# A Perceiver-style layer on one core: context blocks turned between the Q products, K's last chunk behind the first probability transposes, the mixer's small inputs loaded as rows

## The chip, the cores and the metric

One core of a Trainium2 chip runs the whole program. The metric is the device time of one execution in microseconds (us). TensorE is written PE below, VectorE DVE, ScalarE ACT, GpSimd POOL and SyncE SP.

## What is computed

The layer has three parts: cross attention, a state-space mixer and a mixture of experts. The change touches the first and the first small block of the second.

```python
# x: (2, 128, 1024), ctx_1024: (2, 2048, 512), all f32
text = layernorm(x)
q = text @ Wq            # 16 heads of 128
k = ctx @ Wk             # 8 heads of 128, each shared by two Q heads
v = ctx @ Wv
attn = softmax(where(mask, q @ k.T / sqrt(128), -inf))
x = x + (attn @ v) @ Wo
# mixer: proj = layernorm(x) @ in_proj_w.T, a causal convolution of 4 taps (conv_w, conv_b),
# a scan over 64 heads (A_log, dt_bias, D), a gated norm (norm_w), out_proj_w
...
# mixture of experts: gate, 16 experts, one shared expert
```

## The kernel before

Every f32 product is made as three products of split operands: ACT copies an operand to a rounded high part (`hi_...`), DVE or POOL subtracts it from the original for the low part (`lo_...`, `split_...`), and `split3` (lines 70 to 72) issues high by high, high by low and low by high. A 128x128 block is turned on PE by a transpose against the identity into a PSUM bank, from which ACT and DVE take the two parts.

All orders are written out by hand: each engine has one list of work in `attention_block`, and semaphores tie them together. SP issues every DMA from one list, and a wait in that list holds all that follows. A DMA of a 128-row tile of Wq, Wk or Wv has rows of 512 bytes.

- **Start (batch 0).** SP loads eight context tiles (`load_ctx`, two blocks each, into four slots of `q_all`), and x after the second. PE turns the 16 context blocks (`turn_ctx`, line 678, banks `J`) in groups of four with K's four chunks for head 0 between (`project_k`), then the normalised x (line 818). `project_q` follows for 16 units of 24 products each, then `project_v` for two heads in 8 fills. Wq tiles come through four slots (`load_wq`), and their split parts through three.
- **Heads.** There are 16 heads (8 for each batch), taken in 8 pairs. For the first of a pair PE runs `scores` (24 products of 512 columns), all four chunks of K of the second head, and `weigh_values`: three groups of probabilities are turned (`turn_probs`, line 759), and then 8 groups of 6 products of 256 columns (called PV here), each followed by the turning of a later group. ACT's `hi_p` and DVE's `lo_p` split each turned group. For the second of a pair, PE runs `scores` with the first half of `project_out` between, two chunks of K of the next head, the rest of `project_out`, two chunks of K, and `weigh_values`. ACT's list has `hi_k`, `hi_q`, `hi_wv` and `hi_wo` ahead of this `hi_p`. Then `project_v` for the next pair.
- **Batch change (head 7 to head 8, p = 3).** PE turns the 16 context blocks of batch 1 between `scores(7)` and `weigh_values(7)`, from two slots that SP may fill once head 7's q is split (`q_lo`). K of head 8 comes after it. DVE makes the new mask (`ready_mask(1)`) after the 8 value fills.
- **Mixer's small inputs.** `load_mixer_vectors` (lines 889 to 896) issues seven DMAs from the attention's SP list, after the Wq loads. `conv_b`, `norm_w` and `D` go straight into columns, one element of 4 bytes at a time. `mixer_head_block` uses them some 750 us later.

```python
for p in range(PAIRS_OF_HEADS):          # PE's list, before
    first, second, after = 2 * p, 2 * p + 1, 2 * p + 2
    scores(first)
    project_k(second)
    weigh_values(first)
    scores(second, between=lambda: project_out(first, 0))
```

Of the kernel before, what the change touches and what calls it, by code (L numbers as in the profile page):

```python
# [149 lines left out]
def attention_block(nc, sem, x, ctx_in, mask, Wq, Wk, Wv, Wo, t, a, load_quietly):  # L150
# [7 lines left out]
    UNITS = 2 * KVH  # L158
    x_in = sem("x_in")
# [27 lines left out]
    def ctx_slot(b, i):  # L187
        return i % 4 if b == 0 else i % 2

    def ctx_rows(n):  # L190
        return a.q_all[:, n // 2, (n % 2) * KVH:(n % 2 + 1) * KVH, :].rearrange("p h s -> p (h s)")
# [20 lines left out]

    def k_bank(h, c):
        return (A if h % KVH == 0 else J)[c % 2]

    with nc.Block() as block:
        @block.sync
        def _(sp):
            def load_ctx(b, i):
                n = ctx_slot(b, i)  # L220
                if b == 0 and i >= 4:
                    sp.wait_ge(ctx_turned, 2 * (i - 4) + 2)
                elif b and i < 2:
                    sp.wait_ge(q_lo, KVH)
                elif b:
                    sp.wait_ge(ctx_turned, SB + 2 * (i - 2) + 2)
                src = ctx_in[b, i * 2 * P:(i + 1) * 2 * P, :].rearrange("(r p) c -> p r c", p=P)
                sp.dma_start(ctx_rows(n).rearrange("p (r c) -> p r c", r=2), src).then_inc(ctx_loaded[n], 16)
# [55 lines left out]
            load_quietly(sp)  # L284
# [57 lines left out]
        def _(act):  # L342
            def hi_ctx(b, i):
                act.wait_ge(ctx_turned, SB * b + i + 1)
                act.activation(a.ctx_hi[:, :, i * P:(i + 1) * P], J[i % 2][:, :].rearrange("p (c s) -> p c s", c=KC),
# [59 lines left out]
            def hi_p(h):  # L405
                for r in range(GR):
                    act.wait_ge(pt_filled, GR * h + r + 1)
                    act.activation(a.pt_hi[:, r % 3, :], A[r % 3][:, :], ACT.Copy).then_inc(pt_hi, 1)
                    if r == 6:
                        act.wait_ge(rb_filled, h + 1)  # L410
                        act.activation(a.rb[:, :], J[0][:, 0:2 * SEQ], ACT.Copy).then_inc(rb_read, 1)

# [16 lines left out]
            hi_wk(0)  # L429
            for c in range(CH):  # L430
                for i in range(4 * c, 4 * c + 4):
                    hi_ctx(0, i)
                if c == 0:
                    for b in range(BATCH):
                        act.wait_ge(ln_var, b + 1)
# [14 lines left out]
            for u in range(UNITS):  # L450
# [3 lines left out]
                if u == 8:  # L454
                    hi_wv(1)
# [1560 lines left out]
```

## Time and profile before

| | us |
|---|---|
| median of 3 runs | 2186.22 (2184.96 to 2187.71) |
| the profiled execution, its own time | 2185.53 |
| its span | 2183.7 |
| mean granted TensorE clock | 0.969 |

The span is the time from the first to the last instruction in the trace; the profiled execution's own time is 1.8 us longer, and stands 0.7 us below the median. Times in rows are us from the span's start. Attention lasts to about 834 us of it, the mixer and the experts take the rest.

### The profile page before, as it was taken

The numbers are of one execution on the slowest core, as the hardware profiler recorded it, in microseconds if no ns is written. First come the engines' busy times: TensorE is split into PE (matmuls) and PEld (weight loads), VectorE is DVE, ScalarE is ACT, GpSimd is POOL, SyncE is SP. The second block draws the span as 40 slices with busy tenths as digits, with TensorE's granted clock in tenths as the row PEclk, the third lists the DMA queues.
The fourth block names the chain that finished last, engine by engine and source line by source line (L and its number), as shares of the span: only waits on it lengthen the run. The fifth ranks groups of instructions, "written<-read, shape, count | busy, mean of one in ns | idle before, by whom it ended". The sixth has DMA issues, their size and how long they took to land. (4 is left out here: it accounts for less than half of the span.)

```text
span 2183.7 us, 36953 instructions
## 1 busy us (share of the span) xinstructions
PE 2011.6 (92%) x13426; PEld 1834.1 (84%) x13426; DVE 1330.1 (61%) x2392; ACT 881.5 (40%) x1334; POOL 920.4 (42%) x508
## 2 busy tenths in 40 slices
PE   5979999988999995799999978999999999999998
PEld 4968888878878874787888867999999999999998
DVE  4433434444353445799999966666666666666664
ACT  3333434433343443343343334444444444444443
POOL 0002111201221210566666634666666666666664
PEclk9989999989999997899999998999999999999999
DMA  5601011120111102445445429999999999999990
GB/s 167 131 16 49 30 39 35 54 82 25 49 35 35 33 26 73 125 122 134 119 119 134 113 45 200 208 207 191 183 182 196 183 179 188 191 183 185 184 191 20
DMA packets 351893, 254.21 MB, mean 116 GB/s; under 512 B 69056, under 2 KB 342464, under 8 KB 351744
## 3 DMA queue, kind: packets, MB, share of 16 engines
q1 hardware_dynamic: 351744, 252.23, 55.8%
q8 instruction: 93, 1.52, 0.3%
q14 instruction: 56, 0.46, 0.1%
HBM read 251.12 MB, written 1.05 MB: 115 GB/s over the span
## 5 line engine op out<-in xcount | busy, mean ns | idle before, releaser
L1649 POOL TENSOR_TENSOR f_w_lo<-f_wt,f_w_hi 128x1024 fp32r<-128x1024 f32 x198 | 540.6, 2730 | 326.4 <-ACT f_w_hi L1666 326.4
L70 PE MATMUL bank<-t_xn_hi,f_w_hi 128*128 128x256 f32 x1584 | 448.6, 283 | 2.3 <-DVE f_w_lo L1718 1.7
L71 PE MATMUL bank<-t_xn_lo,f_w_hi 128*128 128x256 f32 x1584 | 448.7, 283 | 0.0
L72 PE MATMUL bank<-t_xn_hi,f_w_lo 128*128 128x256 f32 x1584 | 446.6, 282 | 0.0
L1666 ACT ACTIVATE f_w_hi<-f_wt 128x1024 fp32r<-128x1024 f32 x297 | 313.7, 1056 | 77.9 <-DVE f_wt L1704 77.6
L70 PEld LDWEIGHTS bank<-t_xn_hi,f_w_hi 128*128 128x128 f32 x1584 | 298.0, 188 | 7.2 <-DVE f_w_lo L1718 2.4
L71 PEld LDWEIGHTS bank<-t_xn_lo,f_w_hi 128*128 128x128 f32 x1584 | 298.7, 189 | 3.7
L72 PEld LDWEIGHTS bank<-t_xn_hi,f_w_lo 128*128 128x128 f32 x1584 | 301.8, 191 | 0.0
L1704 DVE STREAM_TRANSPOSE f_wt<-f_nat 128x512 f32<-128x512 f32 x396 | 245.9, 678 | 9.0 <-PEq L1403 9.0
L1724 DVE TENSOR_TENSOR f_sgc<-bank,comb 128x256 f32<-128x256 f32 x99 | 42.0, 424 | 275.4 <-ACT bank L1673 271.1
L322 POOL TENSOR_TENSOR a_w_lo<-a_w_nat,a_w_hi 128x1024 fp32r<-128x1024 f32 x31 | 74.1, 2392 | 283.2 <-ACT a_w_hi L369 283.2
L1673 ACT ACTIVATE bank<-bank 128x256 f32<-128x256 f32 x99 | 36.4, 368 | 350.9 <-PE bank L72 350.9
L70 PE MATMUL bank<-t_xn_hi,m_w_hi 128*128 128x256 f32 (+1 forms) x536 | 155.8, 291 | 1.9 <-DVE m_w_lo L1234 1.9
L72 PE MATMUL bank<-f_w_hi,f_a_lo 128*128 128x512 f32 x396 | 156.0, 394 | 0.0
L71 PE MATMUL bank<-f_w_lo,f_a_hi 128*128 128x512 f32 x396 | 155.8, 393 | 0.0
L70 PE MATMUL bank<-f_w_hi,f_a_hi 128*128 128x512 f32 x396 | 154.3, 390 | 0.0
L72 PE MATMUL bank<-t_xn_hi,m_w_lo 128*128 128x256 f32 (+1 forms) x536 | 152.5, 285 | 0.0
L71 PE MATMUL bank<-t_xn_lo,m_w_hi 128*128 128x256 f32 (+1 forms) x536 | 152.2, 284 | 0.0
L72 PE MATMUL bank<-a_wv_hi,a_ctx_lo 128*128 128x256 f32 x512 | 145.0, 283 | 0.0
L70 PE MATMUL bank<-a_wv_hi,a_ctx_hi 128*128 128x256 f32 x512 | 145.0, 283 | 0.0
L71 PE MATMUL bank<-a_wv_lo,a_ctx_hi 128*128 128x256 f32 x512 | 144.9, 283 | 0.0
L310 POOL TENSOR_TENSOR a_wk_lo<-a_kv_nat,a_wk_hi 128x512 fp32r<-128x512 f32 x16 | 20.7, 1291 | 259.4 <-ACT a_wk_hi L353 259.1
(277 smaller groups left out, 4863.3 us busy)
## 6 DMA issues: line engine op xcount, KB each, us to landing
f_nat<-in_L_ffn_w SPq DMA_DIRECT2D x352, 256.0 KB, 6.6
m_nat<-in_L_attn_in_proj_w SPq DMA_DIRECT2D x256, 128.0 KB, 3.2
f_nat_c<-in_L_ffn_w SPq DMA_DIRECT2D x64, 512.0 KB, 11.5
a_w_nat<-in_L_xattn_Wo SPq DMA_DIRECT2D x32, 512.0 KB, 3.3
m_nat_c<-in_L_attn_out_proj_w SPq DMA_DIRECT2D x32, 512.0 KB, 5.1
f_nat_c<-in_L_ffn_w SPq DMA_DIRECT2D x32, 384.0 KB, 8.4
f_nat<-in_L_ffn_shared_w SPq DMA_DIRECT2D x44, 256.0 KB, 10.0
a_q_all<-in_ctx SPq DMA_DIRECT2D x16, 512.0 KB, 4.0
```

Of the source, the lines that this page charges most:

```text
L70: pe.matmul(out, sh, mh, start=first and i == 0, stop=False)
L71: pe.matmul(out, sh, ml, start=False, stop=False)
L72: mm = pe.matmul(out, sl, mh, start=False, stop=last and i == n - 1)
L310: pool.tensor_tensor(a.wk_lo[:, :, :], a.kv_nat[:, 0, :, :], a.wk_hi[:, :, :].bitcast(F32), ALU.subtract).then_inc(wk_lo, 1)
L322: pool.tensor_tensor(wo_split(u, False), a.w_nat[:, :], wo_split(u, True).bitcast(F32), ALU.subtract).then_inc(wo_lo, 1)
L1649: pool.tensor_tensor(f.w_lo[:, at.par, w, :], f.wt[:, at.par, w, :], f.w_hi[:, at.par, w, :].bitcast(F32), ALU.subtract).then_inc(lo_done, 1)
L1666: act.activation(f.w_hi[:, at.par, w, :], f.wt[:, at.par, w, :], ACT.Copy).then_inc(hi_done, 1)
L1673: act.activation(silu_of(at), GBK[at.par][:, 0:TOK], ACT.Silu).then_inc(silu_done, 1)
L1704: ins = dve.transpose(to[:, 2 * e:2 * e + 2], f.nat[:, at.slot, n:n + 2, :].rearrange("p c (k h) -> p c k h", k=KD))
L1724: dve.tensor_tensor(f.sgc[:, at.par, :], silu_of(at), share, ALU.mult).then_inc(weighted, 1)
```

## The change

Five things are done.

1. **Start.** x is loaded first. Context tiles go to `kv_nat` and `w_nat`, two slots in place of four. Only four blocks are turned ahead of the normalised x, two more ahead of each of the Q units 0 to 5 (banks `A`), and K's chunks for head 0 follow the Q units 8 to 11. Wk and Wv of the first heads are loaded after the last context block is turned. ACT and DVE follow in their lists.
2. **Heads.** `turn_probs` 0 and 1, K's last chunk, `turn_probs` 2, then PV. ACT and DVE split the first two groups ahead of the chunk's parts. For the second head of a pair, `hi_wv` moves behind `hi_p` 3, and `hi_wo` behind all of `hi_p`. In the last pair `project_out(first, 1)` stands in the chunk's place.
3. **Batch change.** Three context blocks of batch 1 are turned inside `weigh_values(6)`, behind PV groups 2, 3 and 4; eleven between `scores(7)` and `weigh_values(7)`; two behind head 7's `turn_probs` 1.
4. **Mask.** `ready_mask(1)` moves from after fill 7 to after fill 2.
5. **Mixer's inputs.** `conv_w`, `conv_b` and `norm_w` are loaded as rows of 512 and 2048 bytes, and `D` as rows of 64 values, six DMAs behind the head tiles of the mixer. `mixer_head_block` turns them with six transposes and takes them from bank 6 with five short DVE operations; two operations of DVE's list at its end go.

```diff
             def load_ctx(b, i):
-                n = ctx_slot(b, i)
-                if b == 0 and i >= 4:
-                    sp.wait_ge(ctx_turned, 2 * (i - 4) + 2)
-                elif b and i < 2:
+                if i >= 2:
+                    sp.wait_ge(ctx_turned, SB * b + 2 * (i - 2) + 2)
+                elif b:
                     sp.wait_ge(q_lo, KVH)
...
-            for i in range(2):
-                load_ctx(0, i)
-            load_wk(0)
             for b in range(BATCH):
                 sp.dma_start(t.x_res[:, b, :], x[b]).then_inc(x_in, 16)
-            for i in range(2, 2 * CH):
+            load_ctx(0, 0)
+            load_ctx(0, 1)
+            load_wq(0)
+            load_ctx(0, 2)
+            load_wq(1)
+            load_ctx(0, 3)
+            load_wq(2)
+            load_wq(3)
+            load_mask(0)
+            for i in range(4, 2 * CH):
                 load_ctx(0, i)
-            load_wq(0)
-            load_wq(1)
-            load_mask(0)
+                load_wq(i)
+            load_wq(8)
+            sp.wait_ge(ctx_turned, SB)
+            load_wk(0)
             load_wv(0)
-            for u in range(2, UNITS):
+            load_wq(9)
+            load_wv(1)
+            for u in range(10, UNITS):
                 load_wq(u)
-                if u == 7:
-                    load_wv(1)
-                    load_wk(1)
+            load_wk(1)
             load_wo(0)
             load_mask(1)
             load_wv(2)
-            load_quietly(sp)
...
ACT:
             for u in range(UNITS):
-                if u + 3 < UNITS:
-                    hi_wq(u + 3)
+                if u + 2 < UNITS:
+                    hi_wq(u + 2)
+                if u < 6:
+                    hi_ctx(0, 4 + 2 * u)
+                    hi_ctx(0, 5 + 2 * u)
                 copy_q(u)
-                if u == 8:
+                if u == 7:
+                    hi_wk(0)
+                    hi_wv(0)
+                if 8 <= u < 8 + CH:
+                    hi_k(0, (u - 8,))
+                if u == 10:
                     hi_wv(1)
...
-                hi_k(second)
+                hi_k(second, range(3))
+                hi_p(first, range(2))
+                hi_k(second, (3,))
                 hi_q(second)
-                hi_p(first)
+                hi_p(first, range(2, GR), after == KVH)
...
                 elif after < HEADS:
-                    hi_k(after)
+                    hi_k(after, range(3))
+                    hi_p(second, range(2))
+                    hi_k(after, (3,))
+                else:
+                    hi_p(second, range(2))
                 hi_q(after)
+                hi_p(second, range(2, 4))
                 hi_wv(after + 1)
+                hi_p(second, range(4, GR))
                 hi_wo(2 * second)
-                hi_p(second)
                 hi_ot(second)
...
PE:
-            def weigh_values(h):
+            def weigh_values(h, between=None, turning=False):
                 pe.wait_ge(v_lo, FILLS * (h // 2 + 1))
-                for r in range(3):
+                for r in range(2):
                     turn_probs(h, r)
+                if between is not None:
+                    between()
+                turn_probs(h, 2)
...
                     if r + 3 < GR:
                         turn_probs(h, r + 3)
+                    if turning and 2 <= r < EARLY_TURNS:
+                        turn_ctx(1, r - 2)
...
             for u in range(UNITS):
+                if u < 6:
+                    turn_ctx(0, 4 + 2 * u)
+                    turn_ctx(0, 5 + 2 * u)
                 project_q(u)
+                if 8 <= u < 8 + CH:
+                    project_k(0, (u - 8,))
...
                 scores(first)
-                project_k(second)
-                weigh_values(first)
+                project_k(second, range(3))
+                weigh_values(first, between=lambda: project_k(second, (3,)), turning=after == KVH)
                 scores(second, between=lambda: project_out(first, 0))
                 if after == KVH:
-                    for i in range(SB):
+                    for i in range(EARLY_TURNS - 2, SB - 2):
                         turn_ctx(1, i)
                         if i == 8:
                             project_out(first, 1)
+                    weigh_values(second, between=lambda: [turn_ctx(1, i) for i in range(SB - 2, SB)])
+                    project_k(after)
                 elif after < HEADS:
                     project_k(after, range(2))
                     project_out(first, 1)
-                    project_k(after, range(2, CH))
+                    project_k(after, (2,))
+                    weigh_values(second, between=lambda: project_k(after, (3,)))
                 else:
-                    project_out(first, 1)
-                weigh_values(second)
...
+                    weigh_values(second, between=lambda: project_out(first, 1))
...
mixer_head_block, PE:
+            pe.wait_ge(m.vectors_loaded, 16 * 6)
+            pe.transpose(t.bank[6][:, 0:XB], m.vec_rows[0:XB, 0:P], t.ident[0:XB, 0:XB])
+            for k in range(5):
...
+                mm = pe.transpose(t.bank[6][:, at:at + XB + 2], rows, t.ident[0:XB + 2, 0:XB + 2])
+            mm.then_inc(vectors_turned, 1)
```

`EARLY_TURNS` is 5. After the change SP issues the six loads of the mixer's vectors in the layernorm block that follows attention, right behind the three head tiles.

## Rows read from the trace of the kernel before

**Rows 1.** The page, part 1: busy time, share and count of each engine.
```profile
PE 2011.6 (92%) x13426; PEld 1834.1 (84%) x13426; DVE 1330.1 (61%) x2392; ACT 881.5 (40%) x1334; POOL 920.4 (42%) x508
```

**Rows 2.** Waits of PE: waiter, releaser, us in total, times, longest.
```profile
PE bank L70 <- DVE a_pt_lo L566: 30.1, 32, 2.5
```

**Rows 3.** Windows of five stages: stretch, length, busy us of each engine, PEclk, DMA, GB/s.
```profile
0.00:49.91 49.91, 27.58 (x128) 22.46 (x129) 21.39 (x37) 18.69 (x31) 3.31 (x14) 0.95 0.47 156
49.91:98.52 48.61, 48.61 (x384) 48.61 (x385) 22.21 (x18) 20.16 (x31) 3.33 (x2) 0.94 0.78 174
121.56:142.80 21.24, 7.09 (x26) 5.43 (x25) 5.39 (x16) 3.95 (x4) 1.34 (x1) 0.68 0.14 38
224.43:230.24 5.81, 5.81 (x27) 4.36 (x26) 4.91 (x16) 2.03 (x2) 1.34 (x1) 1.00 0.29 90
508.25:520.58 12.33, 8.07 (x26) 6.11 (x25) 9.62 (x19) 2.69 (x3) 1.33 (x1) 0.72 0.13 43
```

**Rows 4.** Groups of instructions in the first 50 us, forms apart.
```profile
L678 PE MATMUL bank<-t_ident,a_q_all 128*128 128x128 f32 x64 | 12.3, 350 | 18.7 <-DVE a_ctx_lo L503 11.7 <-DMA a_q_all<-in_ctx 7.0
L503 DVE TENSOR_TENSOR a_ctx_lo<-bank,a_ctx_hi 128x512 fp32r<-128x512 f32 x16 | 10.5, 686 | 13.7 <-ACT a_ctx_hi L345 13.7
L345 ACT ACTIVATE a_ctx_hi<-bank 128x512 fp32r<-128x512 f32 x16 | 9.1, 594 | 7.8 <-PE bank L678 7.8
...
L508 DVE TENSOR_TENSOR a_v_lo<-a_p,a_v_hi 128x1024 fp32r<-128x1024 f32 x2 | 2.4, 1220 | 0.3 <-ACT a_v_hi L375 0.3
```

**Rows 5.** Timeline of PE in the start: start, us, line, count, idle before.
```profile
7.01 1.97 PE L678 MATMUL bank<-t_ident,a_q_all 128*128 128x128 f32 x8 [7.01 <-DMA a_q_all<-in_ctx]
...
26.07 1.03 PE L678 MATMUL bank<-t_ident,a_q_all 128*128 128x128 f32 x8
```

**Rows 6.** DMA issues of the whole run: count, KB each, median us to landing.
```profile
a_q_all<-in_ctx SPq DMA_DIRECT2D x16, 512.0 KB, 4.0
a_p<-in_L_xattn_Wq SPq DMA_DIRECT2D x16, 512.0 KB, 5.0
...
t_x_res<-in_x SPq DMA_DIRECT2D x2, 512.0 KB, 7.2
...
t_dcol<-in_L_attn_D SPq DMA_DIRECT2D x2, 8.0 KB, 32.2
```

**Rows 7.** Timeline of PE inside scores(0).
```profile
137.94 0.79 PE L70 MATMUL bank<-a_k_hi,a_q_hi 128*128 128x512 f32 x1 [14.15 <-issue]
```

**Rows 8.** DMA queues from 100 to 134 us: packets, MB, share of 16 engines.
```profile
q1 hardware_dynamic: 3603, 0.01, 4.6%
```

**Rows 9.** DMA queues from 134 to 138 us, in the same columns.
```profile
q8 instruction: 1, 0.02, 1.5%
```

**Rows 10.** Windows: PV of heads 1 and 3; context phase; same columns as rows 3.
```profile
188.16:198.64 10.48, 10.20 (x70) 9.94 (x71) 4.50 (x7) 3.37 (x7) 1.38 (x1) 0.84 0.24 77
275.66:284.59 8.93, 8.67 (x70) 8.41 (x71) 4.50 (x7) 3.37 (x7) 1.38 (x1) 1.00 0.28 88
...
432.94:462.62 29.68, 18.80 (x84) 15.33 (x82) 14.14 (x29) 14.93 (x25) 4.58 (x3) 0.65 0.40 125
```

**Rows 11.** Timeline of PE: first PV product of heads 3 and 12.
```profile
275.66 0.36 PE L70 MATMUL bank<-a_pt_hi,a_v_hi 128*128 128x256 f32 x1 [2.45 <-DVE a_pt_lo L566]
...
707.56 0.36 PE L70 MATMUL bank<-a_pt_hi,a_v_hi 128*128 128x256 f32 x1 [1.13 <-DVE a_pt_lo L566]
```

**Rows 12.** Timeline of SP around the batch change.
```profile
416.44 0.89 SPq L228 DMA_DIRECT2D a_q_all<-in_ctx  x2
```

**Rows 13.** Timeline of PE: scores(8), last Wo product, first head tile.
```profile
514.74 0.80 PE L70 MATMUL bank<-a_k_hi,a_q_hi 128*128 128x512 f32 x1 [4.26 <-DVE a_chunkmax L540]
...
831.02 0.50 PE L70 MATMUL bank<-a_wv_hi,a_ot_hi 128*128 128x512 f32 x1 [1.22 <-POOL a_wv_lo L322]
...
844.62 1.75 PE L1026 MATMUL bank<-t_ident,m_head_nat 128*128 128x128 f32 x7 [2.77 <-ACT m_head_nat L937]
```

**Rows 14.** The page, part 5: POOL's subtraction for Wo.
```profile
L322 POOL TENSOR_TENSOR a_w_lo<-a_w_nat,a_w_hi 128x1024 fp32r<-128x1024 f32 x31 | 74.1, 2392 | 283.2 <-ACT a_w_hi L369 283.2
```

More of the change, by code:

```diff
@@ L158, in attention_block @@
     UNITS = 2 * KVH
+    EARLY_TURNS = 5
     x_in = sem("x_in")
@@ L403, in softmax, with hi_p @@
                                scale=SCALE, accum_out=a.psum[:, j:j + 1]).then_inc(exp_done, 1)
-            def hi_p(h):
-                for r in range(GR):
+            def hi_p(h, groups, turning=False):
+                for r in groups:
                     act.wait_ge(pt_filled, GR * h + r + 1)
@@ L427, in v_steps @@
                         hi_wo(4 * p)
[L429 to L435, printed above, removed]
-                        act.activation(t.std[:, b:b + 1], t.meanvar[:, b, 1:2], ACT.Sqrt,
-                                       bias=t.eps[:, 0:1]).then_inc(ln_std, 1)
-                else:
-                    hi_k(0, (c - 1,))
-            hi_k(0, (CH - 1,))
+            act.wait_ge(ln_chain, 1)
+            act.activation(a.psum[:, 0:1], t.eps[:, 0:1], ACT.Sqrt)
+            for b in range(BATCH):
+                act.wait_ge(ln_var, b + 1)
+                act.activation(t.std[:, b:b + 1], t.meanvar[:, b, 1:2], ACT.Sqrt, bias=t.eps[:, 0:1]).then_inc(ln_std, 1)
+            for i in range(4):
+                hi_ctx(0, i)
             hi_wq(0)
@@ L561, in inverse_sum, with lo_p @@
                                       None, ALU.mult).then_inc(diag_ready, 1)
-            def lo_p(h):
-                for r in range(GR):
+            def lo_p(h, groups, turning=False):
+                for r in groups:
                     dve.wait_ge(pt_hi, GR * h + r + 1)
@@ L627, in _ @@
                 inverse_sum(first)
-                lo_k(second, range(2, CH))
+                lo_k(second, (2,))
+                lo_p(first, range(2))
+                lo_k(second, (3,))
                 lo_q(second)
-                lo_p(first)
+                lo_p(first, range(2, GR), after == KVH)
                 scale_out(first)
@@ L633, in _ @@
                 if after == KVH:
-                    for i in range(2):
+                    for i in range(EARLY_TURNS - 2, SB - 2):
                         lo_ctx(1, i)
                     inverse_sum(second)
-                    for i in range(2, SB):
+                    lo_p(second, range(2))
+                    for i in range(SB - 2, SB):
                         lo_ctx(1, i)
@@ L641, in _ @@
                     inverse_sum(second)
-                    lo_k(after, range(2, CH))
+                    lo_k(after, (2,))
+                    lo_p(second, range(2))
+                    lo_k(after, (3,))
                 else:
                     inverse_sum(second)
+                    lo_p(second, range(2))
                 lo_q(after)
-                lo_p(second)
+                lo_p(second, range(2, GR))
                 scale_out(second)
@@ L655, in _ @@
                             lo_ot(second)
+                        if f == 2 and after == KVH:
+                            ready_mask(1)
                         if f == 5 and after == KVH:
                             add_out(0)
-                    if after == KVH:
-                        ready_mask(1)
                 else:
@@ L966, in _ @@
             c = Chain(dve, chain)
+            dve.wait_ge(vectors_turned, 1)
+            columns = t.bank[6][:, 0:XB + 5 * (XB + 2)]
+            dve.tensor_scalar(m.normw[:, :], columns[:, 0:XB], 0.5, None, ALU.mult).then_inc(vectors_ready, 1)
+            dve.tensor_copy(m.convb[:, :], columns[:, XB:2 * XB + 2]).then_inc(vectors_ready, 1)
+            dve.tensor_copy(m.convw[:, :, :], columns[:, 2 * XB + 2:].rearrange("p (k i) -> p i k", k=4)).then_inc(vectors_ready, 1)
+            for j in range(2):
+                half = slice(j * HP, (j + 1) * HP)
+                dve.tensor_scalar(m.dcol[half, :], m.drow[half, :].rearrange("p (i two) -> p two i", two=2)[:, j, :], 0.5, None,
+                                  ALU.mult).then_inc(vectors_ready, 1)
+            dve.wait_ge(vectors_ready, 5)
             for q in range(5):
```

153 lines of the change are left out of this document (77 added, 76 removed).

## Prediction

> **What bounds the kernel now.** The page first: PE is busy for 92% of the span [rows 1], so what can be won is what PE waits for, and what it does at half clock. The table of waits comes next: the largest wait of PE that the change touches is for the low parts of the turned probabilities, 30.1 us in 32 waits [rows 2]. The windows then show where the rest lies. Before the first Q product PE passes 49.91 us and is busy for 27.58 of them; the 16 Q units after it run without a hole, at 48.61 us [rows 3]. The same 24 products of `scores` take 5.81 us for head 2, but 21.24 us for head 0 and 12.33 us for head 8 [rows 3]: two single holes, with half clock behind each. The rows of the single instructions say what ended each hole. In the mixer and the experts the change moves almost nothing, so I carry them over as they are.
>
> **The start.** The 16 blocks are turned in groups that wait for each other: 18.7 us idle before line 678 in all, 11.7 of it for `a_ctx_lo` and 7.0 for the first landing [rows 4]. After the change only four blocks stand ahead of x. What DVE has to do before Q 0 sets the new start: it worked 21.39 us in the first stretch [rows 3], from which 12 context blocks and 4 chunks of K, 16 operations of 0.69 us (11.0 us), move behind Q 0 [rows 4] (a chunk has the same form), so 10.4 us stay. They begin when x has landed. The first load is issued at about 3.3 us as the first instruction of SP; a tile of the same size needs 4.0 us, and x, behind three others, needed 7.2 [rows 6]. That bounds the landing by 7.3 and 10.5; x is two tiles and first in line, so I take 9. If DVE never waited, Q 0 would start at 19.4. It does wait, for blocks that ACT copies in 0.59 us and PE turns in 1.0 us each (eight transposes in 1.97) [rows 4, 5], twice for a pair: I take 3 us, and 22 us for the start of Q 0. Bounds are 19 and 26.
> Ten blocks then lie between Q units at full clock, 8 transposes in 1.03 us [rows 5], so 5.1 us, and K's 48 products of 512 columns, at 5.81 / 24 = 0.242 us, take 11.6. Before, Q 0 began at 49.9; now the same Q work ends as if it had begun at 22 + 5.1 + 11.6 = 38.7. Gain 11.2 us, between 7 and 14.
> The feed has to hold for that. Context, Wk and Wv move into this stretch, and each Wq load waits for the low part of the unit four before it. A Wq tile lands 5.0 us after its issue [rows 6], and a unit with its two turns lasts 3.0 + 1.0 us. Four slots give it three units, 12 us, so I cost it at nothing. The tightest place is Wq 10: SP issues it only once Wv 0 is split, about 4 us after Q 7. With 5.0 us of landing and 1.2 us on DVE it is ready some 11.5 us after Q 7, and two Q units and two chunks of K (6 + 6 us) cover it with half a microsecond to spare. If that cover goes, ACT stands at `hi_wq(10)` with `copy_q(8)` and `hi_k(0, 0)` behind it, and PE waits for both.
> A trace row bears on the moved transposes: they ran at 1.97 us for eight ahead of the first products, and at 1.03 us right behind K's products [rows 5], so it is the company that set their pace. The Trainium skill (TensorE: Matmul & The Clock Gate, Part 4: PE-mode transpose) says that the fast clock does not engage for transposes, as they don't count as PE work in the same way. By that page the ten moved blocks would cost 5 us more and the start would gain 6; by the row they cost 5.1. The row measures this kernel, and I follow it.
>
> **The small inputs.** PE stops inside `scores(0)` for 14.15 us with nothing that the profile shows to wait for [rows 7]. From 100 to 134 us the data queue moves 3603 packets but 0.01 MB, on 4.6% of the engines, which is less than one engine of 16 [rows 8]: the elements of `D`, whose two loads take 32.2 us to land [rows 6]. It is the only queue that moves anything in that time; no instruction packet comes. One comes between 134 and 138 us [rows 9], and PE goes on at 137.94. I read it as PE's own code, held up behind one engine's elements. With rows of 512 bytes and more this goes, and so does the half clock behind it: 21.24 - 5.81 = 15.4 us. Upper bound 15.4, lower bound nothing, if the code was late for another reason.
> What is added in the mixer's head: six issues by SP behind the head tiles (about 0.5 us each as the two of [rows 12], so 3 us), six transposes of 34 rows, five short DVE operations. PE waits there until 844.62 for ACT in any case, 2.77 us [rows 13], some 10 us after attention's end; issues of 3 us and a landing of 4.0 [rows 6] fit before. Cost nothing, 1.5 us if the landing is late. Two DVE operations leave the end of that block, at most 0.3 us of gain, not counted.
>
> **The heads.** The first PV product waits 1.13 us in the first head of a pair and 2.45 in the second [rows 11]; there ACT had `hi_q`, `hi_wv` and `hi_wo` ahead of `hi_p`. Now K's last chunk (12 x 0.242 = 2.9 us) lies between turn 1 and PV, and ACT and DVE need 0.59 + 0.69 = 1.3 us for a turned group [rows 4] (the same form). Both waits fall to nothing. The chunk also used to cover the exponentials; three chunks are 8.7 us and the two exponentials end some 4 us after `scores`, so that cover holds. Seven first heads (without head 6) give 7.9 us, six second heads (without 7 and 15) 14.7. Three of those six (heads 1, 5, 9) ran PV at a granted clock of 0.84, 10.48 us against 8.93 [rows 10]: with the hole the half clock goes too, 4.7 us. Sum 27.3, lower bound 18 if a third of the waits and the clock stay.
> The order of ACT has a price in the last pair. `hi_wo(30)` used to run ahead of `hi_p`; behind it, it ends at about PV's end. Then POOL 2.4 us [rows 14], load of Wo 31 about 4 (it can't start before, since one buffer holds it) [rows 6], ACT 1.2 (twice 0.59 for twice the size), POOL 2.4: the last product starts 9 to 10 us after PV's end. Before, it started at 831.02 [rows 13], 4.3 us after. Loss 5, of which the hidden `project_out` gives back the 1 us before PV and 1.7 us of its own wait: loss 2.3, at most 5. In other pairs 15 us of value fills lie in between.
>
> **The batch change.** From the end of `scores(7)` to the first PV product is 29.68 us, at granted clock 0.65 [rows 10]. Eleven blocks stay there. Tiles 2 to 7 still wait for SP, which stands at Wo 14 until 2.6 us after `scores(7)`, and land in steps; I work out 23 us, a gain of 6.5. But the three early turns hurt `weigh_values(6)`. In ACT's and DVE's lists each context block stands ahead of the group that PV needs next, so each costs ACT's two copies and DVE's two subtractions, about 2.0 us of wait beside 0.5 of work: 7.6. And the first tile isn't there: its load was issued at 416.44 [rows 12], behind `q_lo(7)`, which now comes after K's last chunk. With 4.0 us to land [rows 6] PE waits 1.8 us more for it. Less 1.0 for the hole ahead of PV: 8.4. Net loss 2, from a gain of 3 to a loss of 6.
>
> **The mask.** DVE makes it in the hole ahead of `scores(8)`, 4.26 us [rows 13]. After fill 2 two banks and a `project_out` cover it: the next low part of V is done about when the fill after next needs it. Gain 12.33 - 5.81 = 6.5, lower bound 3.
>
> **Sum.** 11.2 + 15.4 + 27.3 + 6.5 - 2.3 - 2 = 56.1. The profiled execution has 2185.5, so 2129.4; it stands 0.7 below the median of the runs: 2130.1 us, 2.6% less.
>
> **Rivals.**
> *The code fetch stays late.* By the Trainium skill (DMA: Bandwidth & Descriptors, Queues, rings and completion order) each DMA engine goes round robin between the rows that have work, packet by packet, so a backlog in one row would not hold another row's fetch for long. Here that would mean that PE's hole in `scores(0)` has another cause and stays: 2130.1 + 15.4 = 2145.5. Against it: no instruction packet in 34 us, and PE's restart right behind the first [rows 8, 9]. Chance 0.1.
> *The Q stretch is bound by its loads.* It moved 174 GB/s at a DMA share of 0.78 [rows 3], and now has 3 MB more to move in 16 us more. If the share goes to 1 and units wait, I lose at most what the start gains: 2130 + 9 = 2139. Chance 0.13.
> *Head 6 and the tail cost more.* Loss 6 and 5 at the two places, and clock with it: 2137. Chance 0.13.
> *Slower than before.* The Q units fall into lockstep with SP's list: if each load of Wq were issued only when the unit before it ends, a unit would last 5.0 + 1.2 + 1.2 = 7.4 us (ACT's copy as twice the 0.59 of half its size, DVE's as its row [rows 4]) in place of 3.0, and 16 of them 70 us more: 2130 + 70 = 2200. It decides the sign from 3.5 us of wait per unit on. Four slots speak against it. Chance 0.03.
> *The forecast,* 0.61, with 2122 to 2136 for itself.
>
> **How the numbers follow.** The range takes in the fetch rival and the load rival at the upper end, and the gain bounds of the start and the batch change at the lower (3 + 5 us, and 2 of tail): 2119 to 2146. About 0.2% is what a measurement of this kernel can tell from no change. Faster 0.96, same 0.01, slower 0.03.
>
> **What the new profile would show.** Q 0 starts near 22 us, and the Q stretch lasts near 65. `scores(0)` and `scores(8)` last 5.8 each. PV's waits for `a_pt_lo` fall from 30.1 to below 12, most of them in head 6. A wait of about 2 us for `a_q_all` stands in head 6. The last product of Wo waits for POOL for 5 us or more. The head block starts as before. The forecast is wrong if PE waits for Wq's parts, or if 14 us without a releaser turn up elsewhere.

## The result, and the profile of the changed kernel

| | before | after |
|---|---|---|
| median of 4 runs each, us | 2186.66 (2184.96 to 2187.71) | 2114.63 (2111.87 to 2117.88) |
| ratio, 95% interval | | 0.9672 (0.9655 to 0.9689) |
| profiled execution, its own time | 2185.53 | 2117.88 |
| span | 2183.7 | 2116.2 |
| mean granted TensorE clock | 0.969 | 0.969 |

The change makes the kernel 3.3% faster: 72.0 us by the medians, 67.7 us between the two profiled executions (the one of after was the slowest of its four). The forecast was 2130.1 us, 2119 to 2146. It missed by 15.5 us, and the result lies 4.4 us below the lower end of the range.

The page and the table of waits of the changed kernel, the first against [rows 1], the second (waiter, releaser, us in total, times, longest) against [rows 2]:

```profile
PE 1981.9 (94%) x13432; PEld 1808.8 (85%) x13432; DVE 1327.5 (63%) x2395; ACT 880.8 (42%) x1335; POOL 920.8 (44%) x508
```

```profile
PE bank L705 <- DMA a_w_nat<-in_ctx: 10.9, 1, 10.9
PE bank L705 <- DMA a_q_all<-in_ctx: 10.8, 4, 6.9
PE bank L70 <- DVE a_pt_lo L586: 8.4, 18, 2.0
...
PE bank L70 <- POOL a_wv_lo L328: 3.9, 1, 3.9
```

PV's waits for the low parts fell from 30.1 to 8.4 us. The waits for batch 1's context tiles in `q_all` are 10.8 us, 6.9 of it at one place. PE is also busy for 30 us less than before although it runs six instructions more. A removed wait can explain that only where half clock went with it; the experts, at full clock in both kernels, hold 17 of the 30 (below).

The windows, in the columns of [rows 3], are: ahead of Q 0; the Q units; the first value fills; `scores(0)`; `weigh_values(6)`; from `scores(7)` to the first PV product; `scores(8)`:

```profile
0.00:20.86 20.86, 7.00 (x41) 6.36 (x41) 11.07 (x21) 8.30 (x14) 2.04 (x13) 1.00 0.69 222
20.86:82.74 61.88, 60.90 (x473) 58.29 (x474) 32.11 (x34) 28.71 (x48) 4.00 (x3) 1.00 0.64 185
82.74:105.84 23.10, 23.10 (x195) 23.10 (x194) 5.26 (x8) 7.93 (x13) 2.44 (x2) 1.00 0.04 13
105.84:111.65 5.81, 5.81 (x26) 4.36 (x25) 4.99 (x16) 2.12 (x2) 1.26 (x1) 1.00 0.23 90
369.82:392.04 22.22, 15.24 (x85) 13.81 (x83) 6.78 (x11) 5.80 (x12) 0.00 (x0) 0.69 0.14 47
399.27:424.62 25.35, 14.04 (x69) 11.59 (x67) 9.84 (x21) 10.51 (x18) 2.35 (x1) 0.66 0.44 145
471.13:476.94 5.81, 5.81 (x27) 4.37 (x25) 4.90 (x16) 2.02 (x2) 1.35 (x1) 1.00 0.29 90
```

Both single holes of [rows 3] are gone: `scores(0)` and `scores(8)` last 5.81 us. From 85 to 118 us the elements are gone from the queues: the data queue moves 0.79 MB in 672 packets, and two instruction packets come, where [rows 8] had none from 100 to 134 us:

```profile
q1 hardware_dynamic: 672, 0.79, 6.8%
q8 instruction: 2, 0.03, 0.4%
```

The stages side by side, from the starts of PE's instructions in the two timelines (us, gain positive):

| Stage | forecast | measured |
|---|---|---|
| start, to the first value fill (98.52 to 82.74) | 11.2 | 15.8 |
| `scores(0)` | 15.4 | 15.4 |
| six pairs without batch change (5.6, 3.8, 5.5, 5.6, 3.9, 3.9) | 26.2 | 28.3 |
| pair of the batch change (110.4 to 119.3) | -2 | -8.9 |
| `scores(8)` | 6.5 | 6.5 |
| last pair and last Wo product | -1.2 | -4.9 |
| start of the mixer's layernorm on PE (838.18 to 785.86) | 56.1 | 52.3 |
| from there to the first `f_a` product | 0 | -2.3 |
| experts, from there to the last `f_a` product | 0 | 17.5 |

(The forecast's 27.3 for the heads holds 1.1 for the last pair's first head, which stands in the last pair's row here.) Attention came out within 4 us of the forecast; the miss is the last row. The -2.3 is no price of the new head block: from the layernorm to the mixer's first zeroing product the seven profiles with the old block have 32.9 to 35.7 us, and eight with the new one 32.6 to 35.3. The profile of before was at the low end, and that of after at 35.1.

The experts are not touched by the change, and the granted clock is full in both. Their rows in the groups with forms apart (busy, mean ns | idle before) and the rows of `f_a_hi` (durations, first and last start), before:

```profile
L71 PE MATMUL bank<-t_xn_lo,f_w_hi 128*128 128x256 f32 x1584 | 448.7, 283 | 0.0
```

```profile
L70 PE MATMUL bank<-f_w_hi,f_a_hi x396: 387/389/401, 1344.4 to 2177.1; 128*128 128x512 f32 x198
```

and after:

```profile
L71 PE MATMUL bank<-t_xn_lo,f_w_hi 128*128 128x256 f32 x1584 | 443.0, 280 | 0.0
```

```profile
L70 PE MATMUL bank<-f_w_hi,f_a_hi x396: 389/390/398, 1294.4 to 2109.6; 128*128 128x512 f32 x198
```

832.7 us became 815.2. Each 256-column product of `xn` with an expert's weights is 3 ns shorter. From start to start, the 4559 steps in this stretch from one such product to the next add up to 547.8 us before and 532.2 after, that is 120.2 and 116.7 ns each: 15.6 us of the 17.5. The 1089 steps between two 512-column products add up to 251.1 and 249.2 us (230.6 and 228.8 ns each), which is the other 1.9. The products of the value fills stayed 120.0 ns apart.

### The profile page after: what moved, and what is told of

Its sections match the earlier page's. It is cut to its first block and busy times, and to the rows that moved or that the text cites. A ratio compares the mean times of both kernels' runs of the same rounds, so it can differ in the third digit from the quotient of the medians.

```text
span 2116.2 us, 36981 instructions
## 1 busy us (share of the span) xinstructions
PE 1981.9 (94%) x13432; PEld 1808.8 (85%) x13432; DVE 1327.5 (63%) x2395; ACT 880.8 (42%) x1335; POOL 920.8 (44%) x508
## 5 line engine op out<-in xcount | busy, mean ns | idle before, releaser
L70 PE MATMUL bank<-t_xn_hi,f_w_hi 128*128 128x256 f32 x1584 | 443.6, 280 | 2.2 <-DVE f_w_lo L1764 1.7
L71 PE MATMUL bank<-t_xn_lo,f_w_hi 128*128 128x256 f32 x1584 | 443.0, 280 | 0.0
L316 POOL TENSOR_TENSOR a_wk_lo<-a_kv_nat,a_wk_hi 128x512 fp32r<-128x512 f32 x16 | 20.9, 1304 | 278.3 <-ACT a_wk_hi L359 278.1
```

The lines of the kernel that those rows point to most:

```text
L70: pe.matmul(out, sh, mh, start=first and i == 0, stop=False)
L71: pe.matmul(out, sh, ml, start=False, stop=False)
L316: pool.tensor_tensor(a.wk_lo[:, :, :], a.kv_nat[:, 0, :, :], a.wk_hi[:, :, :].bitcast(F32), ALU.subtract).then_inc(wk_lo, 1)
```

## The experiments

Ratios are against the kernel before, run on the same chip in turns. "Distance" means: SBUF address of the stationary operand (the second name in a PE row) minus that of the moving operand (the first), modulo 128 bytes. The addresses are worked out from the order and the sizes of the tensors in the two programs, each begun at a multiple of 32 bytes, which is what makes the removed ones 1472. In the kernel before, `f_w` minus `t_xn` is 32; the change removes 1472 bytes of permanent tensors behind `xn`, which makes it 96.

### 1. The changed kernel with its tensors where they were

```diff
+        t.pad = sb("pad", [P, 368])      # behind the permanent tensors; never used
```

> The changed kernel with one unused tensor of 1472 bytes per partition at the end of the permanent ones, so that every tensor of the attention, the mixer's weights and the experts lies at the SBUF address that it had in the kernel before; code and order are those of the changed kernel. Theory A (the addresses set the spacing of the products): the 256-column products of the experts go back from 116.8 to 120.1 ns, the experts' item from 8.35 to 8.53 us, and with the 384 Q products and the mixer the time rises by 17 to 25 us, to about 2135. Theory B (something else in the changed program, such as where its code lies or what its transfers do, set the spacing): 2114.6, spacing 116.8 ns.

Measured: 2132.53 us, 0.9774 (0.9753 to 0.9794), against 0.9672 without the pad: 1.0%, 22 us. The gain of the experts is gone to the tenth of a microsecond (832.7 us again), and attention still gains 51.3:

```profile
L71 PE MATMUL bank<-t_xn_lo,f_w_hi 128*128 128x256 f32 x1584 | 448.7, 283 | 0.0
```

```profile
L70 PE MATMUL bank<-f_w_hi,f_a_hi x396: 387/389/393, 1294.4 to 2127.1; 128*128 128x512 f32 x198
```

Theory A holds. The stages that the two profiles show account for 17.5 us in the experts and 1.0 in the attention; by the medians, which were taken on two chips, the difference is 17.9. This run is also what the forecast was about, the change without a shift of addresses. Its median is 2.4 us above the forecast, but the kernel before ran in 2181.6 us on that chip. The ratio gives a gain of 49 us (45 to 54), where the forecast had 56.1: 7 us less, still inside the stated range.

### 2. The kernel before with 64, 32 and 96 bytes of padding

```diff
+        t.pad = sb("pad", [P, 16])       # 16: 64 bytes; 8: 32 bytes; 24: 96 bytes
```

> The kernel before with an unused tensor of 64 bytes per partition at the end of the permanent ones: all later tensors lie 64 bytes higher, which modulo 512 is the shift that the change made (1472 bytes lower). Theory A: the spacing of the 256-column products falls to 116.8 ns, and the time to about 2163 to 2168. Theory B: 2186.7. A third way is that a shift helps, but only one that is the same modulo more than 512 bytes: then the time stays at 2186.7 although the padded changed kernel of the same set is slower.

> As the run with 64 bytes, but 32. Theory A with a period of 128 bytes or more would give either spacing; if the spacing depends only on the address modulo 64, this run is fast or slow in its own way and the one with 64 stays at 2186.7. I expect no gain, 2186, if 64 bytes give the gain.

> The kernel before with 96 unused bytes at the end of the permanent tensors: the distance of the experts' weights from xn, modulo 128, is 0 (it is 32 in the kernel before, spacing 120; 64 in the run with 32 bytes, some 118; 96 with 64 bytes, 116.8). Theory C (only 96, and half-way 64, are fast; the fills with 0 and 32 are slow): 0 is slow, ratio 1.000. Theory D (whatever differs from 32 is fast): ratio 0.992.

Measured: 64 bytes (distance 96) 2165.8 us, 0.9916 (0.9888 to 0.9944); 32 bytes (distance 64) 2174.11, 0.9961 (0.9948 to 0.9974); 96 bytes (distance 0) 2183.46, 0.9987 (0.9976 to 0.9998). One unused tensor of 64 bytes gives 0.8% and changes neither an instruction nor the order. The 32-byte run gained where I expected nothing. The row of the same group with 64 bytes, and then with 96:

```profile
L71 PE MATMUL bank<-t_xn_lo,f_w_hi 128*128 128x256 f32 x1584 | 442.7, 279 | 0.0
```

```profile
L71 PE MATMUL bank<-t_xn_lo,f_w_hi 128*128 128x256 f32 x1584 | 449.3, 284 | 0.0
```

The experts' stretch, 832.7 us at distance 32, lasts 815.4 at 96, 821.6 at 64 and 830.0 at 0. So distances 96 and, for the most part, 64 are fast, 32 and 0 slow (theory C, which was set down after the 32-byte run). The Q products show the same in these runs: 116.7 ns apart at 96, 117.8 at 64, 120.0 at 0 and 32.

### 3. Distance or address, and which stage

```diff
-        t.xn_hi = sb("xn_hi", [P, KD, TOK], F32R)
+        t.pad = sb("pad", [P, 16])       # front: xn shifts too
+        t.xn_hi = sb("xn_hi", [P, KD, TOK], F32R)
...
+            f.pad = sb("pad", [P, 16])   # the other run: only f.w_hi and what lies behind it
             f.w_hi = sb("w_hi", [P, 2, 3, DM], F32R)
```

> The kernel before with the 64 unused bytes ahead of xn_hi in place of behind the permanent tensors: now the moving operand xn of the products shifts by the same 64 bytes as the weights. The run with the pad behind gave 0.9916. Theory A1 (the distance between the two operands modulo 128 bytes counts): the distance is that of the kernel before, so spacing 120 ns and ratio 1.000. Theory A2 (the address of the weights alone counts): spacing 116.8 ns and ratio 0.991. If neither: something between.

> The kernel before with 64 unused bytes in the experts' own tensors, ahead of their split weights w_hi: only w_hi and what lies behind it (w_lo, the activations, wt) shifts; the attention, the mixer and xn stay. Theory A: 98 items at 8.35 in place of 8.53 us, 17.5 us less, ratio 0.992, and nothing gained ahead of the experts. Rival: the gain of the earlier pad came from the rows or the copies loaded into nat, which does not move here: ratio 1.000.

Measured: with the 64 bytes ahead of `xn` 2184.54 us, 0.9991 (0.9981 to 1.0000), products at 120 ns; with the 64 bytes among the experts' tensors alone 2169.1 us, 0.9914 (0.9897 to 0.9930). The row of the same group, first with `xn` shifted too, then with the experts' tensors alone:

```profile
L71 PE MATMUL bank<-t_xn_lo,f_w_hi 128*128 128x256 f32 x1584 | 448.7, 283 | 0.0
```

```profile
L71 PE MATMUL bank<-t_xn_lo,f_w_hi 128*128 128x256 f32 x1584 | 442.8, 280 | 0.0
```

The same weights at the same address are slow or fast as `xn` stands to them, so it is the distance (A1). And the gain belongs to the products that read the shifted weights, not to the loads: in the second run the products of `xn` in the Q units and in the mixer stay 120 ns apart.

### 4. The mixer's small inputs

The kernel before with part 5 of the change alone, tensors kept in place; and the kernel before with its old loads, only issued later:

```diff
-            load_quietly(sp)
...
                 load_wo(2 * after + 1)
+                if p == 0:
+                    load_quietly(sp)
```

> The kernel before with only the fifth part of the change: the mixer's small inputs as rows, loaded behind the head tiles and turned in the mixer's head; 1472 bytes of padding keep all other tensors where they were. The attention keeps its old order. Forecast of the prediction: the hole of 14.15 us in scores(0) goes with the half clock behind it, scores(0) lasts 5.8 us instead of 21.24, 15.4 us less, 2171.3. Rival (the code fetch is late for another reason): hole stays, 2186.7.

> The kernel before with its seven loads of the mixer's small inputs, in their old form, moved in SP's list behind the loads of the first pair, so that they are issued near 226 to 240 us in place of 84 to 100. Theory (the elements of 4 bytes hold up the fetch of PE's code, which comes once in about 20 us): the stretch of scores(0) lasts 5.8 us; no instruction packet of queue q8 comes in some 30 us behind the issues, and PE gets a hole of 5 to 20 us with no releaser near 250 to 275 us; the time is within 8 us of the kernel before. Rival 1 (the hole belongs to its place in the program, such as a jump in PE's code ahead of the heads): it stays in scores(0). Rival 2 (the skill's rule, DMA: Bandwidth & Descriptors, Queues, rings and completion order, that each DMA engine serves its queues in turn, packet by packet, holds against a small backlog): no hole anywhere, 2171.

Measured: the inputs as rows 2169.49 us, 0.9947 (0.9926 to 0.9968), 11.6 us, between 7 and 16. In its profile `scores(0)` lasts 5.81 us, and two instruction packets lie between 96 and 124 us. The later loads give 2178.89 us, 0.9977 (0.9967 to 0.9986), and the hole moved with them. The timeline of PE, and the queues from 225 to 255.5 and from 255.5 to 261 us:

```profile
260.97 0.59 PE L72 MATMUL bank<-a_ctx_hi,a_wk_lo 128*128 128x512 f32 x1 [9.26 <-issue]
```

```profile
q1 hardware_dynamic: 3238, 0.01, 4.7%
...
q1 hardware_dynamic: 1365, 0.89, 52.1%
q8 instruction: 1, 0.02, 1.1%
q14 instruction: 1, 0.01, 0.4%
```

PE stops at 251.7 us, in the middle of K's products this time, with nothing that it waits for. No instruction packet has come for 30 us, the elements of the small inputs are the only packets in that time, and PE goes on right behind the next instruction packets. `scores(0)` of the same run lasts 5.9 us. The hole belongs to the loads and not to its place in the program. Why PE stands 9 us here and 14 there is not shown; how far its code had been fetched when the backlog began would explain it.

### 5. The early turns of the batch change

```diff
-    EARLY_TURNS = 5
+    EARLY_TURNS = 2
...
-                elif h == KVH - 2:
-                    pe.wait_ge(ctx_lo, SB + 3)
```

> The changed kernel without the early turns: no context block of batch 1 is turned inside weigh_values(6); fourteen are turned between scores(7) and weigh_values(7), two behind the first two turned groups as before. Theory (the early turns cost 13 us in weigh_values(6), and the phase after scores(7) is bound by SP, which stands at a load of Wo until 2.6 us after it, so the three blocks turned early saved almost nothing there): weigh_values(6) lasts 9.1 us in place of 22.4, the phase from scores(7) to the first PV product 25.6 to 28, the time falls by 11 to 13 us, to 2102. Rival (the early turns paid for themselves as meant): the phase grows by three blocks of 2 us, and half clock with it, and the time stays at 2112 or more.

Measured: 2102.13 us, 0.9611 (0.9595 to 0.9628), 12.5 us below the changed kernel. The windows of the phase behind `scores(7)` and of `weigh_values(6)`:

```profile
386.32:412.21 25.89, 17.27 (x82) 14.70 (x81) 12.13 (x26) 12.17 (x21) 2.35 (x1) 0.67 0.42 142
370.33:379.34 9.01, 8.74 (x74) 8.49 (x73) 5.04 (x8) 4.51 (x9) 0.00 (x0) 1.00 0.31 116
```

`weigh_values(6)` falls from 22.22 to 9.01 us, and fourteen blocks behind `scores(7)` take as long as eleven did, 25.9 against 25.4. The early turns cost 13 us in `weigh_values(6)` and saved half a microsecond. The timelines of the changed kernel say why, PE and then SP:

```profile
374.94 0.66 PE L705 MATMUL bank<-t_ident,a_q_all 128*128 128x128 f32 x4 [1.46 <-DMA a_q_all<-in_ctx]
...
377.60 0.38 PE L70 MATMUL bank<-a_pt_hi,a_v_hi 128*128 128x256 f32 x1 [2.01 <-DVE a_pt_lo L586]
...
382.56 0.58 PE L70 MATMUL bank<-a_pt_hi,t_xn_hi 128*128 128x256 f32 x1 [2.01 <-DVE a_pt_lo L586]
...
387.41 1.19 PE L798 MATMUL bank<-a_rb,t_ones 128*128 128x256 f32 x2 [1.50 <-DVE a_ctx_lo L523]
...
406.34 1.97 PE L705 MATMUL bank<-t_ident,a_q_all 128*128 128x128 f32 x8 [6.88 <-DMA a_q_all<-in_ctx]
```

```profile
371.30 0.90 SPq L228 DMA_DIRECT2D a_q_all<-in_ctx  x2
...
401.70 0.34 SPq L263 DMA_DIRECT2D a_w_nat<-in_L_xattn_Wo  x1
402.09 16.54 SPq L228 DMA_DIRECT2D a_q_all<-in_ctx  x6
```

The forecast had the late first tile and three waits of 2.0 us. There are two, and one of 1.5 for `broadcast_inverse`; what it missed is the clock. The stretch ran at 0.69, and PE was busy for 15.24 us, against 8.74 at full clock without the three blocks, which are 1.5 us of work. Behind `scores(7)` the blocks turned early only brought PE sooner to tile 2. SP issues it behind Wo 14, 2.8 us after the end of `scores(7)` here and 3.0 without the early turns.

### 6. Is it SP's order that bounds the phase?

```diff
-                load_wo(2 * second)
                 if turning:
                     for i in range(2, 2 * CH):
                         load_ctx(1, i)
+                load_wo(2 * second)
```

> The changed kernel without the early turns (2102.1), and in SP's list the loads of context tiles 2 to 7 of batch 1 ahead of that of Wo 14 instead of behind it. Theory (SP at Wo 14 holds the tiles, but the exponentials in ACT's list hold the copies of the first blocks as well): tile 2 is issued at about 387 instead of 389.3, the phase from scores(7) to the first PV product falls from 25.9 to 22 to 24 us, the time to 2099 to 2101. Rival (two slots and 4 us of landing per tile set the phase): 25 to 26 us and 2102.

Measured: 2101.64 us, 0.9617 (0.9601 to 0.9633), no difference to experiment 5; the phase lasts 26.1 us. My theory fell, the rival held. SP issues tile 2 at 387.3 us, 2 us sooner, but PE's first wait is for the parts of the first blocks, 3.72 us with and without the move; in ACT's list the exponentials of head 7 stand ahead of the copies. That this order is what holds the phase was not tested:

```profile
390.98 1.94 PE L705 MATMUL bank<-t_ident,a_q_all 128*128 128x128 f32 x8 [3.72 <-DVE a_ctx_lo L523]
...
407.69 1.85 PE L705 MATMUL bank<-t_ident,a_q_all 128*128 128x128 f32 x8 [1.54 <-DMA a_q_all<-in_ctx]
```

More slots, or copies ahead of an exponential, were not tried.

### 7. The last pair

```diff
-                hi_p(second, range(2, 4))
+                hi_p(second, (2,))
+                if after == HEADS:
+                    hi_wo(2 * second)
+                hi_p(second, (3,))
                 hi_wv(after + 1)
                 hi_p(second, range(4, GR))
-                hi_wo(2 * second)
+                if after < HEADS:
+                    hi_wo(2 * second)
```

> The changed kernel with hi_wo(30) of the last pair behind hi_p 2 in place of behind all of hi_p. Theory (the order of ACT's list costs the 1.67 and 3.89 us of wait for POOL ahead of the last two Wo tiles): the tile's high part is made at 761 in place of 767 us, both waits go, the last product of Wo ends 5 us earlier, time 2109 to 2110. Rival (the single buffer of Wo and its load of 4 us are the bound whatever the order): 2114.

Measured: 2109.34 us, 0.9640 (0.9624 to 0.9656), 5.3 us below the changed kernel. The high part of Wo 30 is made at 760.6 us in place of 767.1, and the waits of 1.67 and 3.89 us for POOL are gone (1.49 us for `a_ot_lo` stand there now). From PV's end to the last product's end pass 6.3 us, against 11.4. The order of ACT's list cost this time.

### 8. What hides PV's waits

```diff
-                project_k(second, range(3))
-                weigh_values(first, between=lambda: project_k(second, (3,)), turning=after == KVH)
+                if after == KVH:
+                    project_k(second, range(3))
+                    weigh_values(first, between=lambda: project_k(second, (3,)), turning=True)
+                else:
+                    project_k(second)
+                    weigh_values(first)
...
-                    project_k(after, (2,))
-                    weigh_values(second, between=lambda: project_k(after, (3,)))
+                    project_k(after, (2, 3))
+                    weigh_values(second)
```

> The changed kernel, but PE runs K's last chunk ahead of the first turned group again, in all pairs but the one of the batch change and the last; the lists of ACT and DVE keep the new order. Theory (the chunk on PE hides the 1.3 us that ACT and DVE need for a turned group, and the new order of ACT's list alone removes what the second heads waited more): PV waits about 1.1 us in each of 6 first and 6 second heads, 13 us more, 2128. Rival (ACT's order alone was enough): 2115 to 2118. Second rival (half clock comes back with the holes, as in three heads before): 2132.

Measured: 2125.0 us, 0.9726 (0.9706 to 0.9747), 10 to 12 us above the changed kernel. The waits for `a_pt_lo` are 16.2 us in 30 waits, against 8.4 in 18:

```profile
PE bank L70 <- DVE a_pt_lo L586: 16.2, 30, 2.0
```

Both halves of part 2 work. K's chunk on PE is worth 10 to 12 us of the 28, and the order of ACT's and DVE's lists the rest, the half clock of three heads included: with the chunk ahead, the second heads wait no longer than the first, about 0.63 us each ahead of the first PV product (the forecast had 1.1), and all six pairs ran at a granted clock of 1.00, each in 83.6 to 83.7 us. The changed kernel has 82.0, and the kernel before 85.9 to 87.6 without its two single holes.

### 9. The distance in the value fills, and all together

In the fills `wv` is the moving operand and the context the stationary one, 0 apart in both kernels.

```diff
+            a.pad = sb("pad", [P, 24])   # 24: 96 bytes, distance 32; 8: distance 96; 16: distance 64
             a.wv_hi = sb("wv_hi", [P, KC, 2, HD], F32R)
```

> The changed kernel with 96 unused bytes ahead of wv_hi, so that the distance from the context (moving) to Wv's parts goes from a multiple of 128 bytes to 96 more than one; xn to its weights already has 96. Theory: the 1536 products of the value fills go from 120.0 to 116.8 ns, 4.9 us less, 2109.7. Rival (the good distance for one pair of tensors is not the good one for another, or the fills are bound by something else): 2114.6, spacing 120.

> All that gained, together: the changed kernel without early turns, with the context loads ahead of Wo 14, with hi_wo(30) moved forward in the last pair, and with the 96 bytes ahead of wv_hi. If the gains add: 2114.6 - 12.5 - 5 - 4.9 - 1.5 = 2090.7. If the last pair's gain overlaps or the pad does nothing: 2093 to 2098.

> The best kernel so far (2097.2) with 32 in place of 96 unused bytes ahead of wv_hi: the context (stationary) minus wv (moving) is 96 modulo 128, the distance that is fast for the experts. Theory C: the fills' spacing 116.8 ns, 4.9 us less, 2092. Rival (the fills are held at 120 ns by something else than the distance): 2097.

> The same with 64 bytes: distance 64 modulo 128. Theory C: spacing near 118 ns, 2.5 us less than 2097. Rival: 2097.

Measured: the changed kernel with 96 bytes 2111.14 us, 0.9662 (0.9646 to 0.9679), not to be told from 0.9672, and the fills' products still 120.0 ns apart. I had taken the two operands the wrong way round, and this pad gives 32, a slow distance. All gains together with it: 2097.2 us, 0.9604 (0.9588 to 0.9620), in the range named for a pad that does nothing. With 32 bytes (distance 96) 2092.02 us, 0.9574 (0.9555 to 0.9593); with 64 bytes (distance 64) 2091.7, 0.9570 (0.9548 to 0.9592). The fills' products are then 116.8 and 117.1 ns apart, and 1536 x 3.2 ns = 4.9 us is what the medians show, 5.2. The row of the fills with 32 bytes:

```profile
L71 PE MATMUL bank<-a_wv_lo,a_ctx_hi 128*128 128x256 f32 x512 | 142.9, 279 | 0.0
```

These two are the fastest versions: 4.3% faster than before, 22.6 us faster than the change as it was made.

## Why the prediction was wrong

- **The step that failed** is the sentence "In the mixer and the experts the change moves almost nothing, so I carry them over as they are". The change takes 1472 bytes of permanent tensors out, so every later tensor moves, and with them the distance of `xn` to the weights goes from 32 to 96. That is worth 17.5 us in the experts (experiments 1 to 3: the six kernels in which it was set fall in line by their distance, though the value at 64 was found and not forecast) and 1.3 us in the Q units (384 x 3.3 ns). Without it the time would have lain inside the range. The waits said nothing of it, as PE waits for nobody there: the spacing of products at full clock was read as a constant of the chip. In the mixer, the other stage of that sentence, the 256-column products of `xn` went from 119.9 to 116.8 ns too, but it got no shorter by it: from its first zeroing product to its last product with `m_yn` pass 418.7 us before and 417.5 after, and over all runs 415.8 to 420.1 at the slow spacing and 414.7 to 419.4 at the fast one. PE waits there for `m_xs` (17.6 and 17.9 us) and `m_w_lo` (14.3 and 17.1 us) in both kernels.
- **Start**, 15.8 against 11.2. Q 0 starts at 20.9 against 22 (1.1); the distance gives 1.3; and the first 7.6 us of Q units before ran at a granted clock of 0.63, some 2.4 us lost, which I carried over. After, that stretch runs at 1.00. No part of Wq is waited for: the share of the DMA engines is 0.64, and neither the load rival nor the slower one came about. The moved blocks ran at the pace that the prediction took from [rows 5]: eight transposes in 1.04 us in four of the five places between units, and in 1.23 in the first.
- **Small inputs**, 15.4 against 15.4, with its cause shown by moving it (experiment 4). The rival that the fetch is late for another reason falls. That rival rested on the rule of the Trainium skill (DMA: Bandwidth & Descriptors, Queues, rings and completion order) that an engine serves its queues in turn. By it the backlog of one queue should not hold another's; in two runs no instruction packet came for 30 us or more beside 3,200 to 3,600 packets of 4 bytes. The measurement decides. How the two queues share an engine no run here shows. Part 5 alone gained 11.6 us in the whole time, and the 15.4 of the stage lie within its interval of 7 to 16.
- **Heads**, 28.3 against 26.2, clock and all: each pair gained 0.2 to 0.5 us more than forecast.
- **Batch change**, -8.9 against -2. Both terms were off: `weigh_values(6)` cost 13 us where 8.4 were counted, for the half clock, and the phase behind `scores(7)` gained 4.3 and not 6.5.
- **Last pair**, -4.9 against -1.2. The chain through ACT, POOL and the single buffer of Wo was the right one, and its loss of 5 is there: from PV's end to the last product's end pass 11.4 us, against 6.0. The 2.7 us that the moved `project_out` was to give back are not: PE stands 3.4 us for the exponentials ahead of the turned groups, and from `scores(15)` to PV pass 8.4 us, against 8.2.
- **Mask**, 6.5 against 6.5, and the **head block**, nothing against nothing.

Without the shift of addresses the sum would have been about 7 us too good (experiment 1). That it would have been no more is in part luck: start and heads, too low by 5 once the distance is taken out, stood against batch change and last pair, too good by 11.

## What to carry to other kernels

Before calling a stage untouched, compare what the allocator does: a tensor added or removed early moves all that follow, and here 64 unused bytes were worth 0.8%. It counted where PE never waits, and not in the mixer. Small inputs should come in rows, not in elements, even if nobody waits for them: their packets are in the way of code. And work put into an engine's list ahead of what PE needs next costs its own length plus the clock, so what a stage really waits for (here tiles and copies behind `scores(7)`) has to be found first.

## What was not expected of the hardware

- **The spacing of back-to-back products depends on the distance of their operands in SBUF.** For f32 products of 256 columns at full clock: 116.7 to 116.9 ns at a distance of 96 bytes modulo 128, 116.9 to 117.9 at 64, 119.7 to 120.2 at 32 and at 0, for `xn` with the weights of the Q units, the mixer and the experts, and for `wv` with the context. Products of 512 columns were not tried at other distances; those of the experts kept theirs, and still went from 230.6 to 228.8 ns, with 229.2 and 229.9 at 0 and 64. Why is open. For the products of PV with `xn`, which come in sixes between transposes, the picture is another: 119.0 ns at 0, 117.6 to 118.4 at 32 and 96, 116.0 at 64. The period is not shown either: counted modulo 256, the four distances are 160, 192, 224 and 0 in all the long rows, and 96, 64, 32 and 0 in PV. No run tells a period of 128 from one of 256, nor whether PV differs by its sixes or by its distances. The Trainium skill (TensorE: Matmul & The Clock Gate, Part 2: What happens when you issue a matmul) says that the moving operand and the weights are read through two ports of their own, and that loading weights takes no read bandwidth from the running product. The spacings show that the two reads are not free of each other here; by what path they meet is open.
- **A backlog of 4-byte packets stops PE** for 9 to 14 us though it takes only 4.6 or 4.7% of the 16 DMA engines' time, with no releaser in the trace. Part of the time after the hole is at half clock: the granted clock was 0.68 from 121.56 to 142.80 us in the kernel before, and 0.74 from 246.3 to 265.9 us in the run with the later loads.
- **Transposes alone can bring PE to full clock.** In the changed kernel PE runs nothing but transposes until 20.86 us. Nearly all take 417 to 422 ns up to 16.1 us, and 272 or 273 from 16.33 us on:

```profile
10.85 1.97 PE L705 MATMUL bank<-t_ident,a_w_nat 128*128 128x128 f32 x8 [10.85 <-DMA a_w_nat<-in_ctx]
...
15.27 2.42 PE L846 MATMUL bank<-t_ident,a_p 128*128 128x128 f32 x16
17.53 1.04 PE L705 MATMUL bank<-t_ident,a_w_nat 128*128 128x128 f32 x8
```

So transposes need no products beside them for the faster pace. The prediction read the two paces in [rows 5] as a matter of company; its price for the moved blocks was right all the same.
